# Feed-forward joined to the attention block of an adaptive-layer-norm transformer layer

### What does this kernel compute?

```python
mod = (_silu(c) @ wmod).reshape(16, 6, 1, -1)          # sa, ca, ga, sb, cb, gb
h = _layernorm(x) * (1 + ca) + sa
x = x + ga * attention(h)                              # 16 batches, 512 tokens, width 128
h = _layernorm(x) * (1 + cb) + sb
x = x + gb * ffn(h)
# attention, for each of 16 heads and each chunk of 128 tokens:
G = Kc.T @ Kc + RIDGE_EPS * I
W = solve(G, Kc.T @ Vc)                                # 64 x 64
U = I[:, :8]
for _ in range(2): U, _ = qr(W @ U)
S = 0.9 * S + U @ (U.T @ W)
out = 0.125 * (Qc @ S)                                 # then x + out @ Wo
# feed-forward, inner width 352; fp4 = blockwise (16) FP4 quantise and dequantise
gate, y = fp4(x) @ fp4(w_gate).T, fp4(x) @ fp4(w_up).T
return fp4(silu(gate) * y) @ fp4(w_down).T
```

### What was edited?

The two passes become one, `main_pass`, with the buffers of the feed-forward part laid over buffers of the attention part. VectorE makes the hidden input of groups 0 and 1 ahead of the last `orthogonalise`, that of group 2 behind the quantisation of batch 3, and that of group 3 behind batch 11, reading the attention output from SBUF. The hidden input stays in SBUF and is no longer stored. TensorE and ScalarE run the feed-forward of batches 0 to 11 woven with the output chain of the last group, in proportion to the banks each uses, and batches 12 to 15 alone. The down projection leaves PSUM through ScalarE; the bases and factors of the last output are loaded ahead into buffers of their own. The diff, cut to its core (the removed `ffn_pass` is printed above):

```diff
-        self.loaded = [sem(f"hidden_in{i}") for i in range(len(x))]
+        self.loaded = [sem(f"hidden_in{i}") for i in range(2)]
         self.stat_ok, self.rstd_ok, self.pool_chain = sem("hidden_stat"), sem("hidden_rstd"), sem("hidden_pool")
-        self.ready, self.stored = sem("hidden_ready"), sem("hidden_stored")
-    def load(self, sp, n, i, s_x1, s_mod):
+        self.ready, self.used = sem("hidden_ready"), sem("hidden_used")
+    def load_x(self, sp, n, s_x1):
         at = slice(n * GB_N, (n + 1) * GB_N)
-        sp.dma_start(self.x[i], s_x1[at].rearrange("b p c d -> p b c d")).then_inc(self.loaded[i], 16)
-        sp.dma_start(self.md[i], s_mod[at, SB:CB + 1, :].partition_broadcast(P)).then_inc(self.loaded[i], 16)
-    def store(self, sp, n, i, count, s_h):
-        sp.wait_ge(self.ready, count)
-        sp.dma_start(s_h[n * GB_N:(n + 1) * GB_N].rearrange("b p c d -> p b c d"), self.x[i]).then_inc(self.stored, 16)
-    def pool(self, pool, k):
-        pool.wait_ge(self.stat_ok, GB_N * (k + 1))
-        rsqrt_on_pool(self.nc, pool, self.rstd, self.mv[:, :, :, 1], self.nhalf, self.pool_chain, k).then_inc(self.rstd_ok, 1)
-    def vector(self, dve, ch, k, i, passed):
-        V, x, md = self.nc.vector, self.x[i], self.md[i]
-        dve.wait_ge(self.loaded[i], 32 * (k // len(self.x) + 1))
+        sp.dma_start(self.x[n % 2], s_x1[at].rearrange("b p c d -> p b c d")).then_inc(self.loaded[n % 2], 16)
+    def load_md(self, sp, n, s_mod):
+        at = slice(n * GB_N, (n + 1) * GB_N)
+        sp.dma_start(self.md[n % 2], s_mod[at, SB:CB + 1, :].partition_broadcast(P)).then_inc(self.loaded[n % 2], 16)
+    def pool(self, pool, n):
+        pool.wait_ge(self.stat_ok, GB_N * (n + 1))
+        rsqrt_on_pool(self.nc, pool, self.rstd, self.mv[:, :, :, 1], self.nhalf, self.pool_chain, n).then_inc(self.rstd_ok, 1)
+    def vector(self, dve, ch, n, loads, src, passed):
+        V, x, md = self.nc.vector, self.x[n % 2], self.md[n % 2]
+        dve.wait_ge(self.loaded[n % 2], 16 * loads)
         for b in range(GB_N):
-            token_stats(self.nc, ch, x[:, b], self.raw[:, b], self.mv[:, b], self.stat_ok, passed)
-        dve.wait_ge(self.rstd_ok, k + 1)
+            token_stats(self.nc, ch, src[:, b], self.raw[:, b], self.mv[:, b], self.stat_ok, passed)
+        dve.wait_ge(self.rstd_ok, n + 1)
         ch.link(V.scalar_tensor_tensor(self.nm, self.mv[:, :, :, 0], -1.0, self.rstd, ALU.mult, ALU.mult))
         for b in range(GB_N):
             for t in range(NC):
-                last = V.tensor_scalar(x[:, b, t], x[:, b, t], self.rstd[:, b, t:t + 1], self.nm[:, b, t:t + 1], ALU.mult, ALU.add)
+                last = V.tensor_scalar(x[:, b, t], src[:, b, t], self.rstd[:, b, t:t + 1], self.nm[:, b, t:t + 1], ALU.mult, ALU.add)
...
-def ffn_pass(nc, s_wgu, s_wdn, s_mod, s_x1, s_h, out):
...
+        tokens, wide = (NC, D), (NC, FI)
+        hx = region(gram, (GB_N, NC, D), (GB_N, NC, D))
+        hmd = [region(blocks[:, i], (GB_N, 2, D))[0] for i in (0, 2)]
+        w_in, w_in_down, y0, hht_, x2 = region(kept, (2 * NW, D), (FI,), tokens, (NW, NC * P), tokens)
+        hht = hht_.rearrange("p k (t m) -> p k t m", m=P)
+        y1, ht = region(blocks[:, 4], tokens, tokens)
+        x0, x1 = region(blocks[:, 6], tokens, tokens)
+        sg, up, w_gu, gb0, gb1, gb2, ga3 = region(scaled[:], wide, wide, (2, FI), (1, D), (1, D), (1, D), (1, D))
+        hh0, hh1, w_dn, q_amax, q_scale, q_inv, base1 = region(work[:], wide, wide, (NW, D), (NC * NBI,), (NC * NBI,), (NC * NBI,), tokens)
+        base2, base3 = region(wk[:], tokens, tokens)
+        hh, ys, xs, gb = [hh0, hh1], [y0, y1], [x0, x1, x2], [gb0, gb1, gb2]
+        bases = [base_in[:], base1, base2, base3]
+        gas = [ga[:]] + [m[:].rearrange("p (u d) -> p u d", u=1) for m in minus] + [ga3]
         small = [c[:].rearrange("p c d -> p (c d)") for c in cg]
         small_at = lambda at, n: small[at // BANK][:, at % BANK:at % BANK + n]
-        hidden = HiddenInput(
-            nc, sem, [x[:, 0:n_x].rearrange("p (b t d) -> p b t d", t=NC, d=D) for x in (free, kept_free)],
-            [free[:, n_x + i * n_md:n_x + (i + 1) * n_md].rearrange("p (b v d) -> p b v d", v=2, d=D) for i in range(2)],
-            outer_all[:], small_at, nhalf[:])
-        gram_free, kept_read, nhalf_ok = sem("gram_free"), sem("kept_read"), sem("nhalf_ok")
+        hidden = HiddenInput(nc, sem, hx, hmd, outer_all[:], small_at, nhalf[:])
...
+            def turn_rows(self):
+                self.pe.wait_ge(rows_in, 16 * (2 * NW + 1))
+                for i in range(2):
+                    bank = self.u.fill()
+                    for k, (at, n) in enumerate(FI_CHUNKS):
+                        last = nc.tensor.transpose(bank[:, at:at + n], w_in[0:n, NW * i + k], ident[0:n, 0:n])
+                    self.done(last)
+                bank = self.u.fill()
+                for k, (at, n) in enumerate(FI_CHUNKS):
+                    last = nc.tensor.transpose(bank[0:n, k * D:(k + 1) * D], w_in_down[:, at:at + n], ident[:])
+                self.done(last)
+                self.at["rows"] = self.u.mark()
+                yield
...
+            def gate_up(self, b):
+                if b % GB_N == 0:
+                    self.pe.wait_ge(hidden.ready, b // GB_N + 1)
+                bank = self.u.fill()
+                for t in range(NC):
+                    last = nc.tensor.transpose(bank[:, t * P:(t + 1) * P], hx[b // GB_N % 2][:, b % GB_N, t], ident[:])
+                self.done(last)
+                m = self.u.mark()
+                yield
+                if b == 0:
+                    self.u.need(self.at["rows"])
+                self.u.need(m)
+                for t in range(NC):
+                    for i in range(2):
+                        bank = self.u.fill()
+                        last = nc.tensor.matmul(bank[:, 0:FI], ht[:, t], w_gu[:, i], start=True, stop=True)
+                        self.done(last)
+                    yield
+            def down(self, b):
+                self.pe.wait_ge(hhq_ok, b * 2 + 2)
+                for k, (at, n) in enumerate(FI_CHUNKS):
+                    bank = self.u.fill()
+                    for t in range(NC):
+                        last = nc.tensor.transpose(bank[0:n, t * P:(t + 1) * P], hh[b % 2][:, t, at:at + n], ident[:])
+                    self.done(last)
+                m = self.u.mark()
+                yield
+                self.u.need(m)
+                bank = self.u.fill()
+                for t in range(NC):
+                    for k, (at, n) in enumerate(FI_CHUNKS):
+                        last = nc.tensor.matmul(bank[:, t * P:(t + 1) * P], hht[0:n, k, t], w_dn[0:n, k], start=(k == 0), stop=(k == NW - 1))
+                self.done(last)
+                yield
...
+            def gate_up(self, b):
+                bank = self.u.empty()
+                self.move(ht, bank[:].rearrange("p (t d) -> p t d", d=D))
+                if b % GB_N == GB_N - 1:
+                    self.flag(hidden.used)
+                yield
+                if b >= 1:
+                    self.act.wait_ge(hh_ok, b)
+                for t in range(NC):
+                    bank = self.u.empty()
+                    nc.scalar.activation(sg[:, t], bank[:, 0:FI], ACT.Silu).then_inc(emptied, 1)
+                    bank = self.u.empty()
+                    self.move(up[:, t], bank[:, 0:FI])
+                    if t == NC - 1:
+                        self.flag(gate_ok)
+                    yield
+            def down(self, b):
+                for k, (at, n) in enumerate(FI_CHUNKS):
+                    bank = self.u.empty()
+                    self.move(hht[0:n, k], bank[0:n].rearrange("p (t m) -> p t m", m=P))
+                yield
+                if b >= 2:
+                    self.act.wait_ge(out_saved[b % 2], 16 * (b // 2))
+                bank = self.u.empty()
+                self.move(ys[b % 2], bank[:].rearrange("p (t d) -> p t d", d=D))
+                self.flag(y_in)
+                yield
...
-        def walk(e, g, ahead):
+        def walk(e, g):
             e.schur_return(g)
             e.assemble(g)
-            if ahead < 0:
-                e.kept_free()
             straight(e.subspace(g))
-            if ahead >= 0:
-                e.lead_return(g + 1)
-                e.schur(g + 1)
-            if ahead > 0:
-                woven(e, (e.output(g), OUTPUT_UNITS), (feed(e, g + 2), FEED_UNITS))
-            else:
-                straight(e.output(g))
+            e.lead_return(g + 1)
+            e.schur(g + 1)
+        def ffn(e, *steps):
+            for kind, b in steps:
+                yield from (e.gate_up if kind == "g" else e.down)(b)
+        def last_group(e, g):
+            e.schur_return(g)
+            e.assemble(g)
+            e.kept_free()
+            straight(e.subspace(g))
+            straight(e.turn_rows())
+            e.wk_free()
```

(197 more changed lines are left out.)

196 lines of the change are left out of this document (removed).

### Where does the old version spend its time?

The page is one execution under the profiler, slowest core; times in us unless marked ns, Lnnn a source line. Parts: engine busy times, 40 slices in busy tenths (PEclk is TensorE's granted clock), DMA queues, the critical chain, the costliest instruction groups (busy, mean ns, idle before and its releaser), DMA issues. The chain is left out here.

```text
span 1635.9 us, 48649 instructions
## 1 busy us (share of the span) xinstructions
PE 996.0 (61%) x19646; PEld 785.3 (48%) x19646; DVE 1289.8 (79%) x3840; ACT 637.2 (39%) x1355; POOL 225.4 (14%) x152
## 2 busy tenths in 40 slices
PE   2335900693477899677899767744650363477775
PEld 1333600552366667566667656633540351355554
DVE  5884499679996798996798998793689403999997
ACT  3553600362244456344566334522330141143432
POOL 3551001001111003211003211014000012000000
PEclk9975955797698899797999897986795695699998
DMA  2654100001000001200001100001321004122220
GB/s 71 183 172 156 52 0 0 16 21 33 3 3 3 4 16 35 92 4 4 4 21 45 65 4 4 25 13 62 96 92 34 2 15 130 40 63 63 63 63 26
DMA packets 58201, 73.42 MB, mean 45 GB/s; under 512 B 4512, under 2 KB 32880, under 8 KB 57984
## 3 DMA queue, kind: packets, MB, share of 16 engines
q1 hardware_dynamic: 57984, 70.38, 13.7%
HBM read 44.61 MB, written 25.76 MB: 43 GB/s over the span
## 5 line engine op out<-in xcount | busy, mean ns | idle before, releaser
L1596 DVE TENSOR_TENSOR a_outer<-a_blocks 128x512 f32<-128x512 f32 (+19 forms) x608 | 309.3, 542 | 11.7
L1604 DVE TENSOR_TENSOR a_blocks<-a_blocks,a_outer 128x512 f32<-128x512 f32 (+19 forms) x608 | 304.1, 533 | 0.8
L1181 ACT ACTIVATE a_work<-a_bank 128x512 f32<-128x512 f32 x192 | 110.2, 603 | 215.7 <-PE a_bank L945 177.3
L1519 POOL TENSOR_TENSOR a_root<-a_recip,a_half 128x32 f32<-128x32 f32 (+2 forms) x24 | 91.6, 3818 | 699.4 <-DVEq L1619 692.6
L945 PE MATMUL a_bank<-a_ident,a_blocks 128*128 128x128 f32 x256 | 37.3, 315 | 168.7 <-DVE a_blocks L1655 167.0
L892 PE MATMUL a_bank<-a_wk,a_cg 128*128 128x512 f32 x256 | 118.5, 607 | 0.0
L945 PEld LDWEIGHTS a_bank<-a_ident,a_blocks 128*128 128x128 f32 x256 | 36.4, 202 | 169.4 <-DVE a_blocks L1655 127.3
L1181 ACT ACTIVATE a_xb<-a_bank 128x512 f32<-128x512 f32 x112 | 63.4, 596 | 104.9 <-PE a_bank L1080 63.2
L963 PE MATMUL a_bank<-a_solve,a_work 32*32 32x64 f32 x4096 | 57.3, 243 | 70.0 <-issue 56.4
L973 PE MATMUL a_bank<-a_solve,a_minus 128*128 128x256 f32 x256 | 89.7, 511 | 1.2 <-issue 0.2
L963 PEld LDWEIGHTS a_bank<-a_solve,a_work 32*32 32x32 f32 x4096 | 48.1, 112 | 77.0 <-issue 75.7
(11 more groups left out here) (210 smaller groups left out, 2345.2 us busy)
## 6 DMA issues: line engine op xcount, KB each, us to landing
f_x<-in_L_attn_x SPq DMA_DIRECT2D x16, 256.0 KB, 3.1
s_xnt<-f_xt SPq DMA_DIRECT2D x16, 256.0 KB, 2.1
s_c<-f_cm SPq DMA_DIRECT2D x16, 256.0 KB, 2.3
s_base<-f_base SPq DMA_DIRECT2D x16, 256.0 KB, 2.8
a_cg<-s_c SPq DMA_DIRECT2D x16, 256.0 KB, 2.7
a_cc<-s_c SPq DMA_DIRECT2D x16, 256.0 KB, 3.5
a_xnt<-s_xnt SPq DMA_DIRECT2D x16, 256.0 KB, 4.4
a_base_in<-s_base SPq DMA_DIRECT2D x16, 256.0 KB, 2.6
```

Source lines behind the costliest of these rows:

```text
L1181: nc.scalar.activation(out, view, ACT.Copy, scale=scale).then_inc(emptied, 1)
L1519: nc.gpsimd.tensor_tensor(root[:, :, a:b], recip[:, :, a:b], half[:, :, a:b], ALU.pow).then_inc(roots_ok, 1)
L1596: return ch.inc(V.tensor_tensor(product, bcast(column, 2, area.shape[2]), bcast(row, 3, area.shape[3]), ALU.mult))
L1604: return ch.inc(V.tensor_tensor(area, area, product, ALU.add))
```

### How long did it take before?

| | |
|---|---|
| time, median of 3 (lowest, highest) | 1638.16 us (1635.64, 1641.49) |
| the profiled execution: time, span | 1637.69 us, 1635.9 us |
| TensorE busy | 996.0 us (61%) |
| VectorE busy | 1289.8 us (79%) |
| ScalarE busy | 637.2 us (39%) |
| GpSimd busy | 225.4 us (14%) |
| mean granted TensorE clock | 0.833 of full speed |

### What was expected?

Engines take turns; batches 0 to 11 fill VectorE's 83.91 us idle. 1253 + 8 + 190 + 33 + (6 + 33 + 7) + 54 + 12.7: span 1597, plus 2 device time, less a little: 1596 us, range 1573 to 1618.

### Faster or slower?

The kernel now needs 3.1% less time.

| | before | after |
|---|---|---|
| time, median of four (lowest, highest) | 1638.56 us (1635.64, 1641.49) | 1586.24 us (1577.95, 1597.14) |
| ratio of the times, 95% interval | | 0.9685 [0.9621, 0.9748] |
| the profiled execution: time, span | 1637.69 us, 1635.9 us | 1583.38 us, 1581.6 us |
| VectorE busy | 1289.8 us | 1291.9 us |
| TensorE busy | 996.0 us | 993.8 us |

What follows compares the result with a forecast made beforehand.

Steps and rivals of the forecast that it cites:

- Orthogonalising starts at about 1219, the output chain at about 1253: Last orthogonalisation, after two early-loaded hidden groups ending near 1203: starts 34.6 us earlier, at about 1219 us; output chain about 1253.
- First gate 8 us: Start of the woven stretch, behind the output chain's start at 1253: the first gate adds 8 us.
- A woven batch takes 15.8 us: Batches 0 to 11, woven with the last output chain: 15.8 us each instead of 13.5, 190 us for the 12.
- a little: Time TensorE gains during the third hidden group, subtracted from the forecast sum without a figure of its own.
- Third hidden group 33 us between batches 3 and 4: VectorE makes the third hidden group between batches 3 and 4, adding 33 us to the span.
- 6 us of waiting before and 7 us after the fourth group: Fourth hidden group needs the whole output and stands alone: 33 us, with about 6 us waiting before and 7 after.
- Four batches of 13.5 us: The four batches after the fourth hidden group: 13.5 us each, 54 us together.
- last projection and store of 12.7: End of the kernel, behind the last four batches: last projection and store take 12.7 us.
- The strongest way to the other side: Woven stretch: TensorE's and ScalarE's shared order makes both chains wait in series; 19.5 us a woven batch, 1641 us.

### Why the prediction came out as it did

The prediction was 1596 us, range 1573 to 1618; the time is 1586.24. The main cause of the gain is that the first 12 feed-forward batches run during the last output chain, where VectorE had been idle for 83.91 us: with the weaving alone taken out, the kernel took 1623.98 us against 1587.06 on the same chip, 36.9 us. About 6 of these 36.9 us are a side effect: in the kernel without weaving, GpSimd combines the last attention output while VectorE quantises batch 5, and that batch took 22.09 us instead of 13.5. The second cause is the earlier loads of the first two hidden groups: put into the kernel before by themselves they gave 1613.98 us against 1634.92, 20.9 us. The rest of the change, without the weaving, gave nothing: the joined kernel that runs the last output chain alone was 10.0 us slower than the kernel before with the early loads (1623.98 against 1613.98), and 8.6 of these 10 are batch 5. Against the gains stands a cost inside the change. Orthogonalising ahead of the third hidden group is not a gain: with that group put back ahead of it the kernel took 1577.55 us against 1593.35, 15.8 us less. Measured in the traces from the moment when the last factor is handed to TensorE, which the change does not touch, it is 456.7 us against 463.9 to 466.6, so the place behind batch 3 costs 7 to 10 us.

Point by point, the prediction's steps and what was measured in the profiled run:

- **Orthogonalising starts at about 1219, the output chain at about 1253.** They started at 1212.15 and 1246.27. Of these 7 us, 4.5 were there already when the last factor was handed over (1117.71 instead of 1122.22). The mechanism held: VectorE waited for the basis (14.51 us) and no longer the basis for VectorE. What GpSimd does until about 1142 in the kernel before held the first group, as said (a 17.39 us wait, until 1140.20), and cost nothing, since the basis came later anyway.
- **First gate 8 us.** It was 1259.71 - 1246.27 = 13.4 us. TensorE comes out of 33.94 us of idling with a granted clock of 0.50 until 1254; the first 12 gate matmul records took 6.29 us, where the same number took 3.82 us from 1263.42 on, and pieces of the output chain stand between them in the fixed order.
- **A woven batch takes 15.8 us.** This term was mis-sized and is the largest miss. The mean was 14.2; with batch 11 and the finish of batch 10 behind it the stretch took 173 us beside the hidden group, not 190. TensorE's work per batch was estimated well (80.69 / 6 = 13.4 us from batch 5 to batch 11, predicted 13.7), but I had added 2.1 us of waiting on top, and in those six batches, of 14.8 us each, it was 14.8 - 13.4 = 1.4. The second part of the miss is what TensorE catches up while VectorE makes the third hidden group, which the prediction had only as "a little". With that group put back ahead of the orthogonalisation, so that nothing stands between the batches, a woven batch took 15.0 us on average and the stretch 181 us. So about 9 of the 17 us are the waiting put too high, and 8 the catching up. That the pieces of one chain fill the other's waits for ScalarE is my reading of the 91% for which TensorE is busy there; no run isolates it.
- **Third hidden group 33 us between batches 3 and 4.** VectorE spent 33.4 us on it. The prediction took this as a price to be paid and did not see that idle time ahead of the orthogonalisation stood open for it. By the traces of the kernel after and of the one with the group put back ahead, moving it ahead costs 146.6 - 130.4 = 16.2 us before the output chain starts and saves 336.3 - 310.1 = 26.2 behind that. Together that is 10.0 us less, and most of the 15.8 us between the medians. The 7 us missing from 33.4 are what TensorE catches up during the group in the kernel after, the true part of the view that TensorE limits there: without the group, VectorE waited 6.88 us ahead of batch 4.
- **6 us of waiting before and 7 us after the fourth group.** It was 6.65, and 7.76 behind the finish of batch 11. **Four batches of 13.5 us** took 53.5, and the **last projection and store of 12.7** took 13.4. These held.

Added up, the misses are -7 (start), +5 (first gate), -17 (woven batches) and +3 (the rest), about -15 from 1597, which is the measured span of 1581.6. The mechanism was right, and the measured time lies 10 us under the forecast because errors of both signs partly cancel; 4.5 of the -7 are spread in a part that the change does not touch, and that is luck.

The strongest way to the other side, both chains waiting for each other in series at 19.5 us a batch, did not occur. With the weaving taken out, a batch that nothing disturbs takes 13.5 us and the output chain alone about 55 us of TensorE's time line (43 busy). From the first product of batch 0 to that of batch 11 both kernels need the same, 191.2 us unwoven and 190.0 woven; without the 8.6 us that batch 5 loses to the collision with GpSimd the unwoven one would need 182.6 by my estimate, so the output chain added about 7 us to the batches it ran among.

The joined kernel without weaving shows how the parts add: 126.6 us from the last factor to the start of the output chain and 377.5 from there to the end, against 146.7 and 346.2 for the kernel before with early loads alone. It gained 20 us in the first stretch and lost 31 in the second. The third group moved from the first to the second, but the joining of the passes, the dropped store and the 8.6 us collision are in these numbers too. Only the two woven kernels that differ in the place of the group isolate that place, but for the store and reload that one of them adds.

The Trainium skill, page "Perfetto Trace Analysis", section "Optimization Strategies", has as the goal to keep the matmul engine as busy as possible, and where it waits for others, to optimise the engines that block the critical path. The second half is what this case shows; the first alone would mislead, since the kernel with the longer TensorE wait (49.28 us against 33.94) is the faster one, by 15.8 us in the medians.

What stays open: how much of the weaving's 36.9 us would remain if the order of the pieces were another, what the joining of the passes is worth apart from the place of the third group, and whether removing the store of the hidden input is worth anything by itself. None of these was run.

### What carries over to other kernels?

When one engine's stream sets the end, list its idle stretches and ask of each block of its work which stretch it could fill; a block moved out of an idle stretch into a busy one costs most of its length there (here 26.2 of 33.4 us), and that can be more than it brings by letting another engine start sooner (16.2 us). Two chains with many waits on an in-order pair of engines could be woven here at little more than the price of the busier one: 15.0 us a batch with nothing between the batches, where TensorE's work was about 13.4 and a batch alone took 13.5. Ask also what an engine off the critical path does meanwhile: with the last output chain run alone, GpSimd's work on its result fell on a busy stretch of VectorE and cost 8.6 us. When a run-to-run spread is as large as a step under test, compare traces from a point that all kernels share.

### What did the runs show of the hardware?

The clock of TensorE follows the weave. In the woven stretch of the kernel after, from the first product of batch 5 to that of batch 11, the granted clock was 0.98. When TensorE came to the down projection of batch 12 it was 0.50, which is the 1.2 GHz level of the two. It had been 1.00 from 1512 to 1524 and fell while TensorE stood idle for 6.63 us, waiting for the quantisation. Over the hidden group of the last batches, where TensorE was busy for 6.35 of 39.64 us, the mean was 0.59. The same 12 products of the down projection (24 records, as each float32 product shows as two) took longer at the low level. Three windows and TensorE's timeline of the kernel after:

```profile
core 0: us, PE busy (x) PEld busy (x) DVE busy (x) ACT busy (x) POOL busy (x), PEclk, DMA share, GB/s
1360.88:1449.70 88.82, 80.69 (x529) 64.95 (x528) 81.00 (x127) 52.72 (x103) 2.04 (x2) 0.98 0.21 58
1526.50:1532.00 5.50, 4.26 (x19) 3.80 (x19) 5.47 (x10) 1.79 (x3) 0.00 (x0) 0.50 0.00 0
1465.91:1505.55 39.64, 6.35 (x40) 6.10 (x38) 28.60 (x61) 2.86 (x5) 5.72 (x4) 0.59 0.03 8
```

```profile
...
1394.26 2.94 PE L777 MATMUL a_bank<-a_work,a_solve 128*128 128x128 f32 x24 [0.78 <-ACT a_solve L1076]
...
1527.05 2.82 PE L769 MATMUL a_bank<-a_ident,a_work 128*128 128x128 f32 x12 [6.63 <-DVE a_work L472]
1530.56 4.94 PE L777 MATMUL a_bank<-a_work,a_solve 128*128 128x128 f32 x24 [0.68 <-ACT a_solve L1076]
...
```

The products take 4.94 us at the low level and 2.94 in the woven stretch. The Trainium skill, page "TensorE: Matmul & The Clock Gate", section "Part 1: The HAM clock gate", says that the throttled state is the default and that activity releases it; the trace agrees, with 0.50 behind idling and 0.98 in the woven stretch. It bears on few batches: in the kernel before, 12 of the 16 down projections took 2.94 us as well. The gain does not come from the clock, whose mean hardly moved (0.833 to 0.837); in a later run of the kernel after it was 0.800, and the time was still 1589.21 us.

VectorE and GpSimd were both slower where they worked at the same time. With the weaving taken out, GpSimd combined the last attention output from 1417.28 to 1431.48, and VectorE's pairs of 128x704 instructions with two inputs took 3.81 to 3.83 us instead of 1.69; GpSimd's own 128x512 instructions took up to 1.91 us there, and 1.26 to 1.27 where VectorE was waiting. Three runs of the kernel after show the same on batch 11: a pair of 3.17 us instead of 1.62 and a single one of 1.97 instead of 1.62, while the reduction of 1.68 us beside them kept its time. No transfer ran meanwhile in the kernel without weaving (DMA share 0.00 from 1417 to 1431). That the two engines' slow instructions coincide is what the traces show; no run separates them.

The part of the kernel that the change does not touch varied by more than I had expected: among the seven profiled runs the last factor was handed to TensorE between 1115.88 and 1126.50.
